# A wait for landed rows in the dispatch, and six shared-expert units moved from the loop to its front

### What does this kernel compute?

```python
def _ffn(xn, rw, W1, W2):                       # W1 128x256, W2 256x128
    h = xn * rsqrt(mean(xn * xn) + RMS_EPS) * rw
    return silu(h @ W1) @ W2

x = x + attn(layernorm(x))                      # state-space layer, GLU, projection
xf = layernorm(x)
gates = softmax(xf @ router_w)
top_v, top_i = top_k(gates, 2)                  # normalised to sum 1 -> masked
routed = [_ffn(xf, rms_w[e], w1[e], w2[e]) for e in range(14)]
shared = sum(_ffn(xf, rms_w_s[e], w1_s[e], w2_s[e]) for e in range(2))
x = x + einsum('end,ne->nd', routed, masked) + shared
```

### What does the change do?

A constant is changed so that 24 instead of 18 shared units stand ahead of the blocks, and one instead of two stands in each round of the loop. The two among the first six blocks stay. Units 20 to 23 write their result to bank 3 again, so their first waits until VectorE has added units 8 to 11. Before each tile but the first, GpSimd waits until the rows of all tiles before it have landed.

```diff
-    SH_FIRST, SH_FILL, SH_LOOP = 18, 2, 2
+    SH_FIRST, SH_FILL, SH_LOOP = 24, 2, 1
     SH_BASE = SH_FIRST + SH_FILL
-    IN_BANKS, OUT_BANKS = (2, 0, 6), (3, 4, 5)
+    IN_BANKS, OUT_BANKS = (2, 0, 6), (3, 4, 5, 3)
...
                 for i in range(TILES * c, TILES * c + TILES):
+                    if i:
+                        pool.wait_ge(rows_out, 16 * 2 * i)
                     for k in range(2):
                         pool.indirect_dma_start(out=xs_dram.ap(), out_offset=bass.IndirectOffsetOnAxis(ap=pos[:, k, i:i + 1], axis=0),
...
                     finish_pair(it * (UNROLL // 2) + (STEP // 2 + p), STEP // 2 + p)
-                    if p % 3 == 2:
-                        add_looped(it * SH_LOOP + (SH_BASE + p // 3))
+                    if p == 2:
+                        add_looped(it + SH_BASE)
...
-                    if p % 3 == 0:
-                        act.wait_ge(so_ps, it * SH_LOOP + (SH_BASE + p // 3 - 1))
-                        silu_shared(it * SH_LOOP + (SH_BASE + p // 3), p // 3)
+                    if p == 0:
+                        act.wait_ge(so_ps, it + SH_BASE)
+                        silu_shared(it + SH_BASE, 0)
...
                 elif u_ == WOVEN + 8:
                     pe.wait_ge(so_added, WOVEN)
+                elif u_ == WOVEN + 12:
+                    pe.wait_ge(so_added, WOVEN + 4)
...
-                    if p % 3 == 0:
-                        shared_in_loop(it * SH_LOOP + (SH_BASE + p // 3))
-                    if p % 3 == 1:
-                        pe.wait_ge(so_added, it * SH_LOOP + (SH_BASE + p // 3))
-                        shared_out_loop(it * SH_LOOP + (SH_BASE + p // 3), p // 3)
+                    if p == 0:
+                        shared_in_loop(it + SH_BASE)
+                    if p == 1:
+                        pe.wait_ge(so_added, it + SH_BASE)
+                        shared_out_loop(it + SH_BASE, 0)
```

### What does the profiler show before the change?

The page is one execution under the profiler, slowest core; times in us unless marked ns, Lnnn a source line. Parts: engine busy times, 40 slices in busy tenths (PEclk is TensorE's granted clock), DMA queues, the critical chain, the costliest instruction groups (busy, mean ns, idle before and its releaser), DMA issues.

```text
span 415.1 us, 9227 instructions
## 1 busy us (share of the span) xinstructions
PE 287.4 (69%) x2810; PEld 252.9 (61%) x2810; DVE 222.6 (54%) x838; ACT 167.5 (40%) x340; POOL 174.5 (42%) x231
## 2 busy tenths in 40 slices
PE   1965658469677466758538299996887889788800
PEld 1954557367455454545538199996876878687700
DVE  6999987962366357554654031443424244234365
ACT  1576447956465436344532033333233133232300
POOL 2793000017004456447547500554655555646430
PEclk9995889759966796798686689999999899899955
DMA  6750577995000111001101122222222222312279
GB/s 168 256 235 0 143 191 204 277 333 138 0 1 27 33 46 40 32 33 53 33 32 60 58 79 66 54 64 70 68 67 64 76 73 62 89 49 76 60 288 319
DMA packets 54576, 41.67 MB, mean 100 GB/s; under 512 B 6247, under 2 KB 50940, under 8 KB 54032
## 3 DMA queue, kind: packets, MB, share of 16 engines
q1 hardware_dynamic: 47552, 31.60, 26.3%
q0 software_dynamic: 4544, 8.47, 6.4%
q10 hardware_dynamic: 2448, 1.20, 1.0%
HBM read 29.14 MB, written 13.02 MB: 102 GB/s over the span
## 4 chain that ended last, share of the span: by engine, by line
PE 34%; DVE 24%; issue 12%; another core or an unknown queue 12%; DMA 5%; DVEq 5%; ACT 4%; SPq 3%; ACTq 0%
PE bank L1592 6%; PE bank L1603 5%; PE bank L1505 4%; PE bank L1486 3%; PE bank L1382 2%; DVE u L696 2%; PE bank L1564 2%; PE bank L1320 2%; PE bank L1571 2%; DMA area<-kp_dram 2%; DVEq L960 2%; PE bank L1428 2%; PE bank L1583 1%; DVE stats L651 1%
## 5 line engine op out<-in xcount | busy, mean ns | idle before, releaser
L590 POOL DMA_INDIRECT y_dram<-area,ybi x78 | 77.4, 993 | 86.9 <-DVE area L980 66.8
L584 POOL DMA_INDIRECT xs_dram<-area x64 | 62.9, 983 | 67.9 <-issue 41.9
L961 DVE COPY v<-v 128x512 f32 x84 | 36.9, 439 | 31.3 <-issue 31.3
L1603 PE MATMUL bank<-v,xn 128*128 128x128 f32 x312 | 43.5, 284 | 10.4 <-ACT xn L1249 9.5
L1592 PE MATMUL bank<-xn,v 128*128 128x128 f32 x320 | 44.3, 280 | 3.8 <-issue 2.3
L1603 PEld LDWEIGHTS bank<-v,xn 128*128 128x128 f32 x312 | 39.1, 197 | 12.7 <-DVE area L980 11.6
L1592 PEld LDWEIGHTS bank<-xn,v 128*128 128x128 f32 x320 | 39.0, 192 | 6.6 <-issue 3.2
L1249 ACT ACTIVATE xn<-bank 128x512 f32<-128x512 f32 x40 | 24.2, 605 | 42.4 <-PE bank L1592 20.1
L979 DVE COPY ybi<-area 128x2 uint32<-128x2 uint32 x39 | 7.2, 184 | 56.1 <-remote 37.3
L1428 PE MATMUL bank<-wT,v 128*128 128x128 f32 x64 | 14.8, 403 | 23.4 <-DVE v L784 23.4
L1486 PE MATMUL bank<-v 128*128 128x128 f32 x144 | 23.9, 312 | 8.6 <-issue 8.6
(11 more groups left out here) (298 smaller groups left out, 627.8 us busy)
## 6 DMA issues: line engine op xcount, KB each, us to landing
area<-kp_dram SPq DMA_DIRECT2D x12, 512.0 KB, 6.9
area<-xs_dram SPq DMA_DIRECT2D x84, 65.0 KB
area<-y_dram SPq DMA_DIRECT2D x8, 512.0 KB, 6.8
x_sb<-in_L_attn_x SPq DMA_DIRECT2D x4, 512.0 KB, 8.1
area<-ab_dram SPq DMA_DIRECT2D x2, 1024.0 KB, 6.3
xn<-ab_dram SPq DMA_DIRECT2D x2, 1024.0 KB, 11.2
xn<-kp_dram SPq DMA_DIRECT2D x4, 512.0 KB, 7.2
out_x<-x_sb SPq DMA_DIRECT2D x8, 256.0 KB, 6.3
```

The lines of the kernel that those rows point to most:

```text
L584: pool.indirect_dma_start(out=xs_dram.ap(), out_offset=bass.IndirectOffsetOnAxis(ap=pos[:, k, i:i + 1], axis=0), in_=hx[:, i, k, :], in_of ...
L590: pool.indirect_dma_start(out=y_dram.ap(), out_offset=bass.IndirectOffsetOnAxis(ap=ybi[:, z:z + 1].bitcast(U32), axis=0), in_=yb[:, z, :], ...
L961: v.tensor_copy(wc[:, z % STEP], v1_flat.rearrange("p (w m) -> p w m", w=2)[:, :, bass.ds(r, HID)]).then_inc(wc_ready, 1)
L1603: last = mm(bank[4 + p % 2][:, D * j:D * j + D], act_sb[:, p % 3, HID * j + P * c:HID * j + P * c + P], wc[:, (2 * p + j) % STEP, 0, P * c ...
```

### What were the times without the change?

| | |
|---|---|
| median of 3 runs | 415.7 us (413.05 to 416.04) |
| profiled execution | 416.85 us, span of the records 415.1 us |
| PE busy | 287.4 us, 69% |
| DVE busy | 222.6 us, 54% |
| POOL busy | 174.5 us, 42% |
| ACT busy | 167.5 us, 40% |
| mean granted TensorE clock | 0.854 |

### What was predicted before the run?

The prediction took GpSimd's dispatch, the TensorE queue and the loop of expert blocks as bounds. Units ahead +11 us, relieved TensorE -8 and the loop -7 made about -4: 412 us, between 402 and 425.

### What happened to the run time?

Run time went up by 5.1%.

| | before | after |
|---|---|---|
| median, 10 runs each, same chip | 413.26 us (411.92 to 418.15) | 434.03 us (432.08 to 438.38) |
| ratio | 1 | 1.0512, 95% interval 1.0461 to 1.0563 |
| span of the profiled execution | 415.1 us | 433.6 us |
| first scatter of the dispatch begins | 128.76 us | 126.04 us |
| last scatter of the dispatch begins | 234.09 us | 268.61 us |

The kernel became slower by 5%. The profile puts all of it ahead of the blocks: VectorE comes to the first pair 20.4 us later. The blocks themselves take 134.1 us from first to last pair instead of 134.9, and what follows the last pair is 1.1 us shorter. 20.4 - 0.8 - 1.1 gives the 18.5 us between the spans. The medians are 20.8 us apart, as the profiled execution of the kernel before was 3.6 us above its median (416.85 against 413.26) and that of the kernel after 1.4 us above (435.38 against 434.03).

What follows compares the result with a forecast made beforehand.

Steps and rivals of the forecast that it cites:

- the wait itself need not reach the end: GpSimd's dispatch: at 3.6 us per tile only the last two chunks stretch, ending near 244 us, 13 us before the first product.
- a landing 1 us after the issue: GpSimd's dispatch: rows land 1 us after issue; with two issues (2.24 us) and 0.3 us restart, 3.6 us per tile.
- the starved TensorE: TensorE ahead of the blocks, 227 to 238 us: gaps are starved instruction delivery; spaced scatters give back some 8 us.
- the loop returns 6 to 7 us: Loop of expert blocks: six of twelve units leave; half of two lines' 15.6 us is 7.8, of which 6 to 7 counted.
- Eleven us for six more units ahead: TensorE queue ahead of the blocks: six more units of 16 matmuls, at most 1.95 us each, cost about 11 us.
- The way to the other side: TensorE's stall stays or lasts with the dispatch; units cost 11 us, loop returns 6: 424 us; slower by over 1%: 0.31.

### Why was the prediction wrong?

**The main cause of the outcome.** The wait puts the landing of every tile into GpSimd's own chain. Without it, GpSimd issued scatters 1.28 us apart and landings overlapped with the next issues; the 64 took from 128.8 to 235.1 us. With it, a tile takes its two issues, then 2.29 us from the start of the second issue to the landing, then 0.8 us to begin again: 4.36 us in the chain that ended last, and 4.56 on average over the 31 tiles from 126.04 to 267.34 us. The last rows landed at about 271 us, and VectorE came to its first pair of blocks 20.4 us later than before. Two runs show that it is this and nothing else of the wait. With a wait that leaves the newest tile out (before each tile GpSimd waits for all tiles but the one just issued), so that a landing has a tile's issue time to hide in, GpSimd's waits for landings fell from 68.7 us to 1.5, and the time was 422.1 us instead of 434.0. With no wait at all and the units moved, it was 423.1 us. The wait alone, without the moved units, was 5.9% (4.8 to 6.9) slower than the kernel before.

**The step that failed first: "the wait itself need not reach the end".** The prediction gave a tile 3.6 us, found that four tiles then just fit into a chunk's 14.5 us, and let only the last two chunks stretch, to 244 us. The term behind it, a landing 1 us after the issue, was read from the end of the issue's record and the last bytes, with 0.3 us to restart. Measured, it is about 1.3 us after the record's end and 0.8 us of restart. That is less than one microsecond per tile, but four tiles at 4.56 make 18.2 us, which do not fit into 14.5 (the chunks came in fact 14.4 us apart, so even at 3.6 nothing was left over). So the backlog grew from the first chunk on and met all 32 tiles, and 0.96 us on each of them is the 30 us between some 241 us, where 32 tiles of 3.6 us would have ended from a first scatter at 126.0, and the measured 271. The chunk's 14.5 us did not hold either: beside the spaced scatters routing brought a chunk every 10.9 us, and after the first tile GpSimd never had to wait for it. The Trainium skill, "DMA: Bandwidth & Descriptors", section "Anatomy of one DMA — SWDGE (gpsimd) path", fits a DMA issued from GpSimd as 2.0 us plus bytes over 436e3; for one scatter of 66.6 KB (128 rows of 520 bytes) this is an estimate of 2.15 us, and the traces show 2.29 to 2.38. The Trainium skill, "Perfetto Trace Analysis", section "DMA Instruction — SWDGE (GPSIMD)", says that the profiler's end of such an instruction is the end of writing descriptors and not of moving data; the traces agree, with a record of 0.97 us and a landing 2.29 us after its start.

**Right in its size, but off the path: the starved TensorE.** The prediction took TensorE's gaps without a releaser between 227 and 238 us for a side effect of the dense scatters, and expected spacing to give back 8 us. The gaps came to 8.6 us, and after the change they are gone; with the units moved and the scatters dense they came to 11.1 us. With all 64 scatters in one dense row, TensorE issued single products, mostly 2.8 us apart, for some 60 us. That the gaps come from starved instruction delivery, as the prediction took it, no run shows. TensorE ended 24 units at 229 us, where it had ended 18 at 256 us: 27 us earlier with 10.7 us more work. Most of this the prediction did not have: routing, quicker beside the spaced scatters, ended at 197.3 us instead of 221.5. From there to the end of the units TensorE took 31.7 us instead of 34.8, with the gaps gone and a mean granted clock of 0.99 instead of 0.80. The gain was real, but TensorE then idled 44.81 us for the rows.

**Wrong by its size: "the loop returns 6 to 7 us".** Two lines of shared products held 8.2% of the last 190 us of the chain that ended last, and half of that was booked as saved. It was 0.8 us: 134.9 us from VectorE's first pair to its last with twelve units in the loop, 134.1 with six, with the wait at each tile and with none (133.1 where the wait left the newest tile out). The timelines of GpSimd, with one line of VectorE in each, show why. Both kernels beat in the same rhythm, mostly four scatters about 1.28 us apart and then a pause of 2.0 to 2.4 us. Before:

```profile
333.34 0.97 POOL L590 DMA_INDIRECT y_dram<-area,ybi  x1 [2.20 <-DVE area L980]
...
337.26 0.97 POOL L590 DMA_INDIRECT y_dram<-area,ybi  x1 [0.30 <-issue]
339.35 0.17 DVE L979 COPY ybi<-area 128x2 uint32<-128x2 uint32 x1 [2.51 <-remote]
340.63 0.97 POOL L590 DMA_INDIRECT y_dram<-area,ybi  x1 [2.41 <-DVE area L980]
...
347.81 0.97 POOL L590 DMA_INDIRECT y_dram<-area,ybi  x1 [2.29 <-DVE area L980]
```

and after, with half of the units:

```profile
331.90 0.97 POOL L592 DMA_INDIRECT y_dram<-area,ybi  x1 [2.12 <-DVE area L982]
...
335.73 0.97 POOL L592 DMA_INDIRECT y_dram<-area,ybi  x1 [0.30 <-issue]
337.74 0.17 DVE L981 COPY ybi<-area 128x2 uint32<-128x2 uint32 x1 [2.52 <-PE bank L1607]
339.02 0.97 POOL L592 DMA_INDIRECT y_dram<-area,ybi  x1 [2.33 <-DVE area L982]
...
346.15 0.97 POOL L592 DMA_INDIRECT y_dram<-area,ybi  x1 [2.25 <-DVE area L982]
```

That is 7.1 to 7.3 us for two pairs in either. The beat adds up without TensorE's shared products: the fourth scatter is issued 3.8 to 3.9 us after the first, VectorE begins on the next pair 2.0 to 2.1 us after that, and the next scatter follows 1.3 us later. So the share that a line holds of the chain was no measure of what its removal saves. Why VectorE begins just then is not shown.

**The sum.** Eleven us for six more units ahead, less 8 for the relieved TensorE, less 7 from the loop, was to turn 415.7 us into 412. The units without the wait cost 9.8 us by the medians (423.07 against 413.27), which the loop returned hardly at all. With the wait, TensorE was no longer the path ahead of the blocks, so neither the units nor the relieved stall counted; the dispatch did. The way to the other side that the prediction named, TensorE's stall not relieved, was to give 424 us. That is close to the 423.07 us of the units without the wait, but it is not what happened in the whole change.

### What carries over to other kernels?

Before a wait on landings is put into an issuing engine's loop, compare what it adds per turn with the slack per turn. Here 32 turns had to fit between 128.8 us and the first load of rows at 247.0 us; 64 issues at 1.28 us fill 82 of those 118 us, which leaves 1.1 us per tile, while the wait added 2.0 (4.56 instead of 2.56). To bound what is in flight without paying for the landing, wait for the turn before the last one. And take lines off a chain only after asking what beats the time: where one engine shows the same period with the work and without it, the work was filler.

### What did the runs show of the hardware?

Scatters issued back to back by GpSimd slow other engines that do not depend on them. From the first chunk to the seventh, routing takes 14.4 us per chunk beside scatters 1.28 us apart, also where each wait leaves the newest tile out, 10.9 us with the wait at each tile, and 10.6 us with no scatter beside it. The timeline of VectorE before shows where it goes:

```profile
154.63 0.27 DVE L862 TENSOR_TENSOR u<-u,bank 128x112 f32<-128x112 f32 x1 [2.71 <-remote]
168.93 0.27 DVE L862 TENSOR_TENSOR u<-u,bank 128x112 f32<-128x112 f32 x1 [3.47 <-remote]
183.32 0.27 DVE L862 TENSOR_TENSOR u<-u,bank 128x112 f32<-128x112 f32 x1 [3.26 <-remote]
```

This instruction waits for TensorE's ranks, which were there 2.3 to 3.5 us earlier. In six chunks (the second to the seventh) it waits 20.9 us in all and starts 2.3 to 2.6 us after the last scatter of the chunk before was issued, which is about that scatter's landing, if a landing takes the 2.29 to 2.38 us seen after the change. For the eighth chunk it starts at 219.29 us, amid dense scatters, after a wait of only 0.6 us that TensorE ends; so scatters in flight do not hold it every time. With the wait at each tile this instruction waits 5.0 us in eight chunks, and TensorE releases it. The loop shows a like pause: from 300 us on, in the kernels before and after, VectorE begins again after each pause 1.7 to 2.1 us after the last scatter was issued. What holds VectorE, and what holds TensorE's single products, the traces do not show: that it comes with the dense scatters is shown, the mechanism is open. Also open is why the three kernels with 24 units ahead had routed their first chunk by 124.1 to 124.8 us and the three with 18 only by 127.5 to 128.3 us: each profile is of one execution, and that of the kernel before was 3.6 us above its median.
